# Moving the load of group 3's Q' from its own score stage into the P xn stage of group 2

### Which function is being tuned?

```python
xn = _layernorm(x, axis=-1)
K, Q, V = xn @ Wk.T, xn @ Wq.T, xn @ Wv.T
scores = Q @ K.T / sqrt(2048)              # causal
out = round(softmax(scores) @ V * 1e4) / 1e4
x = x + out + ffn(xn)      # ffn: 8-bit fake-quantised matmul, bias, relu, fake quantisation
```

### What was edited?

The load of Q' of group 3 is issued ahead of the request of item `pv_items(2)[4]` (the fifth of the eight xn items of F of group 2), hence right behind that of the fourth, instead of ahead of the request of the first keys of D of group 3. It still waits for `pH` at 32, and Q' of group 2 is loaded where it was.

```diff
-        if stage == "D" and part == 0 and G >= 2:
-            if G == 3:
-                q.wait_ge(s.pH, 4 * OUT_FIRST[2])
-            load_qp(G)
+        if stage == "D" and part == 0 and G == 2:
+            load_qp(2)
+        if stage == "F" and part == pv_items(2)[4] and G == 2:
+            q.wait_ge(s.pH, 4 * OUT_FIRST[2])
+            load_qp(3)
         if stage != "H":
             ring_load(q, d, u, items[r])
```

### What does the profiler show before the change?

One profiled execution on the slowest core, in us unless ns is written; L12 is line 12 of the kernel. 1 busy time (PEld: TensorE's weight loads), 2 busy tenths in 40 slices (PEclk: granted clock), 3 DMA queues, 4 the chain that ended last, 5 costly groups with the idle time before them and its releaser, 6 DMA issues.

```text
span 1462.0 us, 19931 instructions; the slowest of 8 cores (1448.6 to 1462.0 us)
## 1 busy us (share of the span) xinstructions
PE 1423.0 (97%) x7473; PEld 690.4 (47%) x7473; DVE 716.4 (49%) x1137; ACT 380.4 (26%) x464; POOL 202.3 (14%) x237
## 2 busy tenths in 40 slices
PE   6999988999999999999999999999999999999998
PEld 2445544544444444444445654444445444544443
DVE  0056766558886157676652342376632122640046
ACT  0036556523333224442331410211101002420000
POOL 3011111100000033333411010111110001110010
PEclk9999999999999999999999999999999999999999
DMA  9977999734554176695469896896799748994783
GB/s 150 170 206 232 250 248 264 264 129 155 180 180 155 36 255 210 209 338 202 144 225 335 295 308 247 148 226 212 263 256 338 258 156 143 242 320 187 161 177 123
DMA packets 85726, 314.27 MB, mean 215 GB/s; under 512 B 7280, under 2 KB 32000, under 8 KB 69888
## 3 DMA queue, kind: packets, MB, share of 16 engines
q0 software_dynamic: 25888, 131.12, 35.3%
q1 hardware_dynamic: 34016, 135.74, 29.1%
q10 hardware_dynamic: 25728, 46.15, 9.2%
HBM read 279.45 MB, written 75.51 MB: 243 GB/s over the span
## 4 chain that ended last, share of the span: by engine, by line
PE 85%; DMA 8%; DVE 3%; ACT 2%; issue 2%; POOL 1%; ACTq 0%; SPq 0%; DVEq 0%; POOLq 0%
PE pspool L928 15%; PE pspool L797 15%; PE pspool L869 15%; PE pspool L821 14%; PE pspool L909 13%; PE pspool L773 5%; DMA nxS<-pool 3%; PE pspool L758 2%; DMA pool<-wq 2%; DMA pool<-xnTx 2%; ACT pool L949 1%; PE pspool L728 1%; DMA pool<-qpS 1%; PE pspool L887 1%; PE pspool L848 1%
## 5 line engine op out<-in xcount | busy, mean ns | idle before, releaser
L869 PE MATMUL pspool<-pool 128*128 128x512 bf16 (+1 forms) x1152 | 238.7, 369 | 3.8 <-DMA pool<-xnTx 3.4
L928 PE MATMUL pspool<-pool 128*128 128x512 bf16 x1024 | 231.6, 381 | 0.0
L797 PE MATMUL pspool<-pool 128*128 128x512 bf16 x1024 | 224.7, 379 | 0.0
L821 PE MATMUL pspool<-pool 128*128 128x512 bf16 x1024 | 222.5, 379 | 0.0
L909 PE MATMUL pspool<-pool 128*128 128x512 bf16 (+3 forms) x1152 | 218.4, 352 | 0.0
L773 PE MATMUL pspool<-pool 128*128 128x512 bf16 x768 | 175.4, 382 | 0.4 <-ACT pool L969 0.4
L869 PEld LDWEIGHTS pspool<-pool 128*128 128x128 bf16 x1152 | 112.8, 98 | 126.3 <-issue 8.9
L909 PEld LDWEIGHTS pspool<-pool 128*128 128x128 bf16 x1152 | 108.9, 98 | 109.8 <-issue 0.2
L821 PEld LDWEIGHTS pspool<-pool 128*128 128x128 bf16 x1024 | 99.9, 98 | 118.9
L797 PEld LDWEIGHTS pspool<-pool 128*128 128x128 bf16 x1024 | 100.2, 98 | 116.0
L928 PEld LDWEIGHTS pspool<-pool 128*128 128x128 bf16 x1024 | 98.3, 98 | 109.8 <-issue 5.9
(11 more groups left out here) (95 smaller groups left out, 1071.6 us busy)
## 6 DMA issues: line engine op xcount, KB each, us to landing
pool<-xnS SPq DMA_DIRECT2D x36, 1024.0 KB, 10.3
pool<-wv POOLq DMA_DIRECT2D x24, 1024.0 KB, 14.0
pool<-xnTo SPq DMA_DIRECT2D x20, 1024.0 KB, 11.8
pool<-xnTx SPq DMA_DIRECT2D x20, 1024.0 KB, 18.0
pool<-xo SPq DMA_DIRECT2D x16, 1024.0 KB, 10.9
pool<-fker POOLq DMA_DIRECT2D x16, 1024.0 KB, 5.5
pool<-xx POOLq DMA_DIRECT2D x16, 1024.0 KB, 7.4
pool<-xo POOLq DMA_DIRECT2D x16, 1024.0 KB, 13.7
```

The lines of the kernel that those rows point to most:

```text
L797: p = t.matmul(chunk3(m.bank(b), 128), u.m[c][:, 128 * e:128 * e + 128], chunk3(u.xnT[G % 2], E)[:, :, 128 * c:128 * c + 128], start=c == ...
L821: p = t.matmul(m.bank(b), u.nxl[n % 4][:, 128 * c:128 * c + 128], u.nk[:, E * c + 512 * f:E * c + 512 * f + 512], start=c == 0, stop=c == ...
L869: p = t.matmul(chunk3(m.bank(bk, 256 if half else 512), 128), lhs, rhs, start=c == 0, stop=c == NCH - 1)
L928: p = t.matmul(m.bank(bk), u.pv[g % 2][:, 512 * c + 128 * j:512 * c + 128 * j + 128], wv[:, 512 * c:512 * c + 512], start=c == 0, stop=c = ...
```

### How fast was the old version?

| | us |
|---|---|
| time, median of 3 runs | 1551.04 |
| the 3 runs | 1551.04, 1594.04, 1466.06 |
| the profiled execution, its own time | 1463.59 |
| its span on the slowest core (core 5) | 1462.0 |
| spans of the 8 cores | 1448.6 to 1462.0 |
| TensorE matmul busy | 1423.0 (97%) |
| DMA queue of GpSimd (q0), share of 16 engines | 35.3% |
| DMA queue of SyncE (q1), share of 16 engines | 29.1% |

### What was expected?

The prediction took the kernel to be bound by TensorE where the change acts; 3.37 us of gap and about 1 us of slow matmuls gave 3 to 5 us, 4 us off the 1551 us median: 1547 us, range 1457 to 1592 us.

### Faster or slower?

Change in run time: -0.51%.

| | before | after |
|---|---|---|
| time, median of 8 runs | 1465.7 us | 1458.57 us |
| the profiled execution, its own time | 1463.59 us | 1457.6 us |
| its span on the slowest core | 1462.0 us (core 5) | 1456.1 us (core 1) |

The ratio of the times is 0.9949 with a 95% interval of 0.9936 to 0.9963: 5.4 to 9.4 us faster, 7.5 us in the middle. The medians of 8 include the three runs of before that were known ahead; two of these three (1551.04 and 1594.04 us) lie far above the other six (1461.77 to 1467.95 us), as the runs here do in which the cores of a die show a lower granted clock, so that 1551 us is no measure of this change, and the ratio leaves such runs out.

The account below looks back on a forecast made before the run.

Parts of the forecast that it names:

- the gap: TensorE stands still 3.37 us on the first keys, between P xn of group 2 and scores of group 3; removable.
- the level: Whole kernel: 4 us taken off the measured median of before, 1551 us, giving 1547 us.
- 15 to 20 us after their request: First keys of group 3, asked for at 1111.84 us, land by about 1130 us, before TensorE needs them at 1133.85.
- for most of that time the keys queue behind: On SyncE's queue, the keys' 25.2 us landing is mostly spent behind 2 MB of Q', landing about 1125.8 us.
- The strongest way to a slower kernel: P xn of group 2: fifth xn item behind Q' lands at 1103.0 us, TensorE waits 5 us, kernel 2 us slower.
- The sum: Gap before the scores of group 3 plus slow first matmuls behind it: 3 to 5 us of 1462, or 0.3%.
- about 1 us of lower clock: First score matmuls of group 3 behind the gap run at granted clock 0.81; about 1 us can come off.
- The stated range: Kernel time 1457 to 1592 us, taken from three runs of before lying between 1466 and 1594 us.

### Why was the prediction right about the gap and wrong about its cause, its size and the level?

**The main cause.** From about 1075 us to the end of the P xn stage of group 2 the 16 DMA engines are full (shares of 0.99 and more on the slowest cores before and after), and two queues share them: SyncE's, whose xn items, Q' and first keys TensorE needs by the end of the stage, and GpSimd's, whose late key tiles and loads of x are needed later (the loads of x some 120 us later). Before, SyncE's queue got 11.50 MB through in the 73 us of the stage and GpSimd's 10.42, and TensorE waited 2.5 to 4.5 us for the first keys on five cores. With Q' asked for at 1062 us, ahead of GpSimd's burst, it lands in 13.3 us; SyncE's queue has 9.09 MB through when the keys are asked for instead of 6.74, and 13.00 MB by the end of the stage, and no core waits. Of the 2.35 MB more up to the keys, 1.66 MB are taken from GpSimd's queue and 0.68 MB are more traffic in all, in time in which the engines were not full before (a share of 0.80 from 1060 to 1075 us). The direct witness for GpSimd's part is a kernel with Q' left at its old place and only two 1 MB loads of x on GpSimd's queue put off, from 1107 and 1116 us to 1139: SyncE's queue moved 13.33 MB, no core waited, and the time fell to 0.9957 of before (0.9942 to 0.9972), against 0.9949 (0.9936 to 0.9963) for the change. That the change wins by SyncE's early bytes is read from its queues; how much the idle time and how much GpSimd's share gave, no run separates.

**Where the gap is and that it closes: right.** The prediction took the gain from TensorE's wait on the first keys, expected them 15 to 20 us after their request, and found nothing else that would wait. They landed in 18.7 us on the core shown (25.2 before), and the score stage began without a gap.

**Why the keys were late: wrong.** The step that failed is "for most of that time the keys queue behind" Q': the order on SyncE's queue was taken for the cause, and GpSimd's queue got no term at all. Q' did stand ahead of the keys for 14 of their 25.2 us, but the runs show that this is neither enough for the wait nor needed for late keys. It is not enough: with Q' left ahead of the keys and GpSimd's two loads put off, the keys took 14.8 to 19.8 us over the cores and none waited. It is not needed: with Q' asked for at 1075.62 us and in memory at 1099.8 us, 11 us before the request of the keys, they still took 25.0 us; with Q' at the old time on ScalarE's queue they took 25.6 us, TensorE waited 2.0 to 2.6 us on some cores before an xn item, and the time was 0.9984 of before (0.9970 to 0.9998). So the 18.7 us came out as forecast for another reason than the one given. The Trainium skill's page "DMA: Bandwidth & Descriptors", section "Queues, rings and completion order", says that each DMA engine goes round the queues that have work, packet by packet. The runs agree: on a queue of its own the same 2 MB landed in 18.1 us instead of 27.3, and an xn item asked for beside it took 24.2 us, 17.3 before.

**The strongest way to a slower kernel: the right danger at the wrong time.** The prediction feared that a later xn item would be held up behind a Q' of 27.3 us. At 1062 us the engines are not yet full and Q' took 13.3 us, so no item was late. Asked for at 1075.6 us it took 24.2 us, the seventh item came 3.2 us late, and the time was 0.9998 of before (0.9984 to 1.0012): 14 us of request time decide over the whole gain.

**The size: 3 to 5 us forecast, 5.4 to 9.4 measured.** The sum was 3.37 us of wait and about 1 us of lower clock behind it, read from one core. For that core it was about right: its two stages took 4.8 us more than with the change. But the time is that of the slowest core, which changes from execution to execution, and the five cores that waited lost 4.4 to 7.5 us. The term that was mis-sized most is the clock: 1.3 to 2.8 us, not 1. In the kernel before with the gap filled by 16 matmuls, and the keys as late, the scores took 100.2 to 100.4 us on every core, against 101.5 to 103.0 on those that had waited. This cost does not follow every wait: with GpSimd's loads for the late tiles held back, three cores waited 2.25 to 3.32 us at an undiminished clock. Of the 5.9 us between the two profiled spans, 4.8 lie in these two stages of the slowest core; 0.9 lies in the out stage of group 2 (62.7 against 61.7 us), which no run ties to the change.

**The level: 1547 us forecast, 1458.57 measured.** The sum was taken off the median of three runs, 1551 us. The profiled execution stood beside it with 1463.59 us; that was the kernel's own time, as the eight runs (median 1465.7 us) show. Taking the 4 us off 1463.59 would have given 1459.6 us. The stated range, 1457 to 1592 us, was called that of the three runs; its lower end lies 9 us below the fastest of them (1466.06), more than the 3 to 5 us of the sum allow. That 1458.57 falls inside it is luck.

### What carries over to other kernels?

When the DMA engines are full and TensorE waits for the last load, add up what each queue moved up to that wait: the load that is late need not be held by the one ahead of it on its own queue, but by loads on another queue that nobody needs yet. Ask for the needed bytes before the other queue's burst begins, or put the other queue's later-needed loads off until the wait is past; both worked here. Moving the load within the full stretch, or to another queue, mostly chose who waits. And price a wait of TensorE with the slow matmuls that may follow it, on all cores and not only the one on the page.

### What did the runs show of the hardware that was not expected?

On core 7 of the kernel before, a wait of 4.5 us of TensorE brought 5 us at a granted clock of 0.50, 12 matmuls instead of 24. With the gap filled, 3.62 us of other matmuls and 1.29 us of wait on core 1, the clock stayed at 1.00. The length of the wait alone did not decide it: a wait of 2.50 us on core 1 of the kernel before gave a granted clock of 0.76 and 0.90 in the 5 us around its end and the 5 us behind them, one of 3.32 us on core 5 with the late tiles held back left it at 1.00. And 2 MB landed in 13.3 us at 1062 us, in 24.2 us at 1076 us and in 27.3 us at 1098 us: the landing time of a load told more of what else was in flight than of its size.
